# Output projection as seven block products instead of eight

**Trace summary.** How to read it: one execution, slowest core, us unless ns; L and a number is a source line. 1 busy time by engine, 2 the same in 40 slices (tenths; PEclk the granted TensorE clock), 3 DMA queues, 4 the chain that set the end, 5 groups by cost and what they waited for, 6 DMA issues and landing times. The chain is left out here.

```text
span 3390.7 us, 69362 instructions
## 1 busy us (share of the span) xinstructions
PE 3281.0 (97%) x22398; PEld 3026.4 (89%) x22398; DVE 2257.2 (67%) x6132; ACT 1763.5 (52%) x4307; POOL 1338.1 (39%) x2391
## 2 busy tenths in 40 slices
PE   7799999999899999999899999999999999999999
PEld 5688899987778888888899999999999998888878
DVE  6445644445478787788888888878888886323274
ACT  4323322233337788888666666666666665322222
POOL 0231100000017888888566666656666663100002
PEclk9899999999999999999999999999999999999999
DMA  5413422334645555556766666656666675533353
GB/s 207 136 58 71 127 82 80 86 105 144 208 143 184 173 170 175 185 175 207 244 219 221 213 221 220 220 186 216 217 221 219 213 231 189 173 106 102 114 184 103
DMA packets 448050, 571.93 MB, mean 169 GB/s; under 512 B 171657, under 2 KB 330185, under 8 KB 430794
## 3 DMA queue, kind: packets, MB, share of 16 engines
q1 hardware_dynamic: 427978, 429.08, 39.8%
q0 software_dynamic: 19712, 138.42, 11.6%
HBM read 394.60 MB, written 172.75 MB: 167 GB/s over the span
## 5 line engine op out<-in xcount | busy, mean ns | idle before, releaser
L2623 PE MATMUL l2a_x<-l2a_pt,l2a_V 128*128 128x128 f32 x4096 | 542.0, 275 | 0.8 <-DVE l2a_pn L2557 0.8
L2623 PEld LDWEIGHTS l2a_x<-l2a_pt,l2a_V 128*128 128x128 f32 x4096 | 498.6, 192 | 1.1 <-issue 1.1
L2535 DVE CUSTOM_DVE_ANT_0 l2a_sm<-l2a_s,l2a_B 128x544 f32<-128x544 f32 x512 | 370.2, 723 | 153.1 <-PE l2a_s L197 144.7
L2344 POOL CAST l2a_K<-cache 128x256 fp32r x768 | 306.9, 449 | 226.6 <-issue 226.6
L2489 ACT ACTIVATE l2a_p<-l2a_sm,l2a_st 128x544 f32<-128x544 f32 x512 | 379.8, 742 | 25.5 <-DVE l2a_st L2535 25.3
L2344 POOL CAST keys<-cache 128x256 fp32r x750 | 303.2, 451 | 175.2 <-issue 175.2
L2475 ACT ACTIVATE l2a_pt<-l2a_t 128x512 f32<-128x512 f32 x512 | 305.6, 597 | 102.1 <-PE l2a_t L2606 102.0
L2606 PE MATMUL l2a_t<-ident,l2a_p 128*128 128x128 f32 x2048 | 307.4, 273 | 5.2 <-ACT l2a_ao L2482 5.2
L2482 ACT ACTIVATE l2a_ao<-l2a_x 128x128 f32<-128x128 f32 x512 | 142.2, 278 | 279.7 <-PE l2a_x L2624 279.7
L2547 DVE TENSOR_SCALAR l2a_p<-l2a_p,l2a_st 128x512 f32<-128x512 f32 x512 | 270.7, 529 | 18.3
L197 PE MATMUL l2q_pa<-keys,cache 128*128 128x512 f32 (+1 forms) x1024 | 266.6, 342 | 3.4 <-DVE head L143 3.4
(11 more groups left out here) (855 smaller groups left out, 8592.3 us busy)
## 6 DMA issues: line engine op xcount, KB each, us to landing
s_qT<-l2q_qo SPq DMA_DIRECT2D x128, 512.0 KB, 2.8
head<-s_qT SPq DMA_DIRECT2D x64, 512.0 KB, 6.0
l2a_Q<-s_qT SPq DMA_DIRECT2D x64, 512.0 KB, 5.3
s_ao<-l2a_ao SPq DMA_DIRECT2D x64, 512.0 KB, 6.1
l2o_a<-s_ao SPq DMA_DIRECT2D x128, 256.0 KB, 3.0
s_kn<-l2q_ko SPq DMA_DIRECT2D x128, 128.0 KB, 2.9
head<-s_kn SPq DMA_DIRECT2D x32, 512.0 KB, 6.0
wqraw<-in_wqkv SPq DMA_DIRECT2D x32, 384.0 KB, 3.7
```

The source lines that it names most:

```text
L2344: e.tensor_copy(K[:, j:j + 1, :, :].rearrange("p a z n -> p a (z n)"), Kall[:, bass.ds(v, 1), :, :].rearrange("p a z n -> p a (z n)")).the ...
L2535: dve.tensor_tensor_reduce(out=smr[sc % 2][:, :], in0=ps_s[sc % 2][:, 224:768], in1=Br[g % 2][:, :], scale=-SCALE, scalar=3e38, op0=ALU.ad ...
L2623: pe.matmul(px[:, P:256], V[:, k * D + hg * P:k * D + hg * P + P], pt[:, k, :], start=k == 0, stop=False)
```

**Starting point.**

- median of 3 runs: 3390.24 us (3388.87 to 3394.83)
- the profiled execution: 3392.49 us, its span 3390.7 us
- TensorE busy: 3281.0 us (97%)
- VectorE, ScalarE, GpSimd busy: 67%, 52%, 39%
- DMA moved: 571.93 MB, 169 GB/s on average
- first mixture's tiles: about 920 to 995 us
- attention: to 2862 us
- output projection: 2870 to 3221 us, 1536 matmuls of 512 columns

**Computes.**

```python
o = jnp.einsum('bhqk,bkhd->bqhd', probs, v_all)
o = o.reshape(bsz, seqlen, HQ * D)
return jnp.einsum('bse,de->bsd', o, Wo)
...
x = x + _L1_ffn_ref(_L1_cond_ref(...), ...)   # its mixture runs as moe kind 1
x = x + _L2_ffn_ref(_L2_cond_ref(...), ...)   # the attention, then moe kind 2
```

**Patch.** The projection's 512 output rows, 4096 inner rows and 2048 tokens are each cut in two, and the four block products of each inner half become seven products in all (Winograd's form of Strassen's way): tokens are paired by sequence (even, odd), the inner halves are the halves of the heads. Each product is 256 x 2048 by 1024 tokens. Sums of weight blocks (four of 256 x 2048) are formed by GpSimd in the first mixture and stored to DRAM. Sums of attention's output blocks (four) are formed by GpSimd in attention, two sequences at a time, and are stored beside three of the four blocks themselves. The projection streams both operands in raw form, weights in 36 fetches of 0.5 MB, the operand in 28 parts of 2 MB in four buffers that take the place of the key cache; three of the parts are fetched in attention's last units. VectorE adds the products' results from PSUM into four output blocks in SBUF. The first and last product go through half of the tokens at a time. The second mixture's weights lie in the key cache's place too.

```diff
+        if kind == 1:
+            @block.gpsimd
+            def _(pool):
+                for k in range(16):
+                    a12, a22, a21, a11 = (wr[k][:, e, :] for e in range(4))
+                    s1, s2, s3, s4 = (ws[k][:, e, :] for e in range(4))
+                    pool.wait_ge(*wr.landed(k))
+                    if k >= 2:
+                        pool.wait_ge(*ws.landed(k - 2))
+                    pool.tensor_tensor(s1, a21, a22, ALU.add).then_inc(summed, 1)
+                    pool.tensor_tensor(s3, a11, a21, ALU.subtract).then_inc(summed, 1)
+                    pool.wait_ge(summed, 4 * k + 1)
+                    pool.tensor_tensor(s2, s1, a11, ALU.subtract).then_inc(summed, 1)
+                    pool.wait_ge(summed, 4 * k + 3)
+                    pool.tensor_tensor(s4, a12, s2, ALU.subtract).then_inc(summed, 1)
         @block.sync
         def _(sp):
+            def whole_weights(k):
+                if k >= 2:
+                    sp.wait_ge(summed, 4 * (k - 1))
+                sp.dma_start(wr[k][:, :, :], A["wo4"][:, :, k, :].rearrange("b p n -> p b n")).then_inc(wr.sem(k), 16)
+            def weight_sums(k):
+                sp.wait_ge(summed, 4 * k + 4)
+                sp.dma_start(S["wos"][:, :, k, :].rearrange("b p n -> p b n"), ws[k][:, :, :]).then_inc(ws.sem(k), 16)
...
+                if kind == 1:
+                    whole_weights(tt)
+                    if tt:
+                        weight_sums(tt - 1)
                 if tt == NT // 2:
                     before.clear(sp)
+            if kind == 1:
+                weight_sums(15)
...
+            def pair_at(k):
+                half, m = divmod(k, NB // 2)
+                return S["ao"][half, m // 2, :, :, m % 2, :]
+            def store_combos(k):
+                sp.wait_ge(combined, 4 * k + 4)
+                sp.dma_start(pair_at(k)[:, 3:7, :], combos[k][:, :, :]).then_inc(combos.sem(k), 16)
...
+                    sp.dma_start(pair_at(k)[:, 0:3, :], quads[k][:, 0:3, :]).then_inc(quads.sem(k), 16)
+                if pv is not None and pv % 8 == 2 and pv >= 8:
+                    store_combos(pv // 8 - 1)
...
+                        sp.dma_start(st0[:, :, :].rearrange("p (k a) n -> p k (a n)", k=8),
+                                     A["wo4"][3, :, 0:8, :]).then_inc(S["wo_in"], 16)
+                    if sc == U - 5:
+                        sp.wait_ge(pages_v, copied_v(G - 1))
+                        sp.wait_ge(pages_g, copied_g(G - 1))
+                        for q, last in enumerate((NB // 4, 3 * NB // 4, NB // 2)):
+                            for k in (last - 2, last - 1):
+                                sp.wait_ge(*quads.landed(k))
+                            S["parts"].fetch(sp, q)
+            store_combos(G // 2 - 1)
...
+            def combine(k):
+                b11, b21, b22, b12 = (quads[k][:, e, :] for e in range(4))
+                t1, t2, t3, t4 = (combos[k][:, e, :] for e in range(4))
+                pool.wait_ge(o_copied, 8 * k + 8)
+                if k:
+                    pool.wait_ge(*combos.landed(k - 1))
+                pool.tensor_tensor(t1, b12, b11, ALU.subtract).then_inc(combined, 1)
+                pool.tensor_tensor(t3, b22, b12, ALU.subtract).then_inc(combined, 1)
+                pool.wait_ge(combined, 4 * k + 1)
+                pool.tensor_tensor(t2, b22, t1, ALU.subtract).then_inc(combined, 1)
+                pool.wait_ge(combined, 4 * k + 3)
+                pool.tensor_tensor(t4, b21, t2, ALU.subtract).then_inc(combined, 1)
...
+                if hg == 2 and g % 2 and g >= 3:
+                    combine((g - 3) // 2)
...
+            combine(G // 2 - 1)
...
-                        act.wait_ge(*ao.landed(k - 2))
-                    act.activation(ao[k][:, hg, :, 32 * (g % 2):32 * (g % 2) + 32],
-                                   ps_x[pv % 2][:, P:256].rearrange("p (h s) -> p h s", h=4), ACT.Copy).then_inc(o_copied, 1)
+                        act.wait_ge(*quads.landed(k - 2))
+                        act.wait_ge(combined, 4 * (k - 1))
+                    act.activation(quads[k][:, (0, 1, 3, 2)[2 * (g % 2) + hg // 2], P * (hg % 2):P * (hg % 2) + P],
+                                   ps_x[pv % 2][:, P:256], ACT.Copy).then_inc(o_copied, 1)
...
+    def __init__(self, S, sems):
+        self.ao, self.sems = S["ao"], sems
+        self.bufs = [S["nc"].alloc_sbuf_tensor_at(f"part{i}", [P, 4096], F32, offset=S["cache_at"] + 16384 * i)[:, :] for i in range(4)]
+        self.keys = []
+        for p in range(7):
+            halves, cols = ((p, h, n) for h in range(2) for n in range(2)), ((p, h, n) for n in range(2) for h in range(2))
+            self.keys += cols if p in (0, 6) else halves
+        self.number = {k: q for q, k in enumerate(self.keys)}
+    def fetch(self, sp, q):
+        p, h, n = self.keys[q]
+        c = (0, 1, 4, 3, 5, 2, 6)[p]
+        sp.dma_start(self.bufs[q % 4].rearrange("p (k x) -> p k x", k=8),
+                     self.ao[h, 8 * n:8 * n + 8, :, c].rearrange("k p j x -> p k (j x)")).then_inc(self.sems[q % 4], 16)
...
+    weights_of = (("wo4", 3), ("wo4", 0), ("wos", 1), ("wos", 0), ("wos", 2), ("wos", 3), ("wo4", 1))
+    chain = (X, Y, X, Y, X, Y, X)
+    steps = []
+    for p in range(7):
+        if p in (0, 6):
+            steps += [(p, k, (n,)) for n in range(2) for k in range(16)]
+        else:
+            steps += [(p, k, (0, 1)) for k in range(16)]
...
+            def raw(u):
+                if 2 <= u < N // 4:
+                    p, k, _ = steps[4 * u]
+                    if u >= 2 + NA:
+                        sp.wait_ge(w_lo, 4 * (u - NA) + 4)
+                    home, c = weights_of[p]
+                    if home == "wos":
+                        for i in range(2):
+                            sp.wait_ge(*S["wos_stores"].landed(14 + i))
+                    sp.dma_start(raws[(u - 2) % NA].rearrange("p (k n) -> p k n", k=4),
+                                 (A if home == "wo4" else S)[home][c, :, k:k + 4, :]).then_inc(raw_in[(u - 2) % NA], 16)
...
+            for u in range(2, 2 + NA):
+                raw(u)
+            for k in (uses - 2, uses - 1):
+                sp.wait_ge(*before_q.landed(k))
+            parts.fetch(sp, 3)
+            sp.wait_ge(*before_c.landed(uses - 1))
...
+                if s >= 8 and s % 4 == 3:
+                    raw(s // 4 + NA)
+                for q in range(len(parts.keys) - 4):
+                    if last_step[q] == s:
+                        sp.wait_ge(b_lo, tile_at[s + 1])
+                        parts.fetch(sp, q + 4)
...
+                if s == N - 12:
+                    sp.wait_ge(finished, 4)
+                    sp.wait_ge(x_added, 10)
+                    store(1, 0)
+                    for z in (*d_sems[0], d_sems[1][0]):
+                        sp.wait_ge(z, 16)
+                    for t in range(3):
+                        sp.dma_start(dr[t][:, :].rearrange("p (k n) -> p k n", k=4),
+                                     rows_of(S["d"], 0, 4)[:, :, t * P:(t + 1) * P]).then_inc(dr.sem(t), 16)
+            sp.wait_ge(x_added, 12)
+            store(1, 1)
...
+            def high(s):
+                if s < N:
+                    p, k, ns = steps[s]
+                    raw_ready(act, s)
+                    if s >= 4:
+                        act.wait_ge(out_mm, s - 3)
+                    act.activation(wp[s % 4][0][:, :], raw_of(s), ACT.Copy).then_inc(w_hi, 1)
+                    for z, n in enumerate(ns):
+                        t = tile_at[s] + z
+                        q = parts.number[p, k // 8, n]
+                        act.wait_ge(*parts.landed(q))
+                        if t >= 6:
+                            act.wait_ge(out_mm, max(i for i in range(N) if tile_at[i] <= t - 6) + 1)
+                        act.activation(bp[t % 6][0][:, :].rearrange("p (b s) -> p b s", s=32), parts.tile(q, k % 8), ACT.Copy).then_inc(b_hi, 1)
...
+            high(0)
+            high(1)
+            for s in range(N):
+                high(s + 2)
...
+            def low(s):
+                if s < N:
+                    p, k, ns = steps[s]
+                    dve.wait_ge(w_hi, s + 1)
+                    low_part(dve, sl(wp[s % 4], S_, S_), raw_of(s)).then_inc(w_lo, 1)
+                    for z, n in enumerate(ns):
+                        t = tile_at[s] + z
+                        dve.wait_ge(b_hi, t + 1)
+                        low_part(dve, [y[:, :].rearrange("p (b s) -> p b s", s=32) for y in bp[t % 6]],
+                                 parts.tile(parts.number[p, k // 8, n], k % 8)).then_inc(b_lo, 1)
...
+            def add(p, m, n, e):
+                c11, c12, c21, c22 = out(0, m, n, 0), out(0, m, n, 1), out(1, m, n, 0), out(1, m, n, 1)
+                at = 2 * n + m + 1
+                dve.wait_ge(out_mm, e + 1)
+                if p == 1:
+                    dve.wait_ge(x_copied, at)
```

(215 more changed lines are left out.)

82 lines of the change are left out of this document (21 added, 61 removed).

**After the run.** The kernel needs nearly the same time, 0.2% less.

With the change the kernel takes 3385.22 us (median of 20 runs, 3380.22 to 3388.78), against 3391.09 us before: ratio 0.998, 95% interval 0.9974 to 0.9987, 5.9 us or 0.17% less. One of the 20 runs of the kernel before took 12285.0 us, which a median hardly feels. The profiled execution took 3381.99 us, its span 3380.2 us, 3.2 us under that median; between the two traces 10.5 us are gained.

What follows compares the result with a forecast made beforehand. TensorE was taken to bound the kernel in the output projection; -43 (matmuls) - 4 (early fetches) + 4 (stalls) + 15 (first mixture) + 5 (its end) = -23 us, giving 3367 us, range 3345 to 3388 us 8 times in 10.

Steps and rivals of the forecast that it cites:

- within 0.2%: Whole kernel: the outcome of a time within 0.2% of the kernel before, given a chance of 0.10.
- 192 matmuls fewer at 0.226 us: Output projection: 192 of 1536 matmuls of the same shape leave TensorE's path, 43 us less.
- The 4 us of stalls: Projection: stalls where products end and sums begin, 4 us more.
- the streamed operand hides: Projection: 71 MB in about 303 us, 234 GB/s at about 0.71 of the DMA engines, expected to be hidden.
- the first mixture costs 15 us: First mixture: 30.1 MB need 90 us at the full rate of about 334 GB/s, against its 75 us; 15 us more.
- its end 5 us more: First mixture's end: SyncE waits for the last sums before the next stage's fetches, 5 us more.
- attention would cost nothing: Attention: GpSimd's four sums per two sequences take 3.1 us in every 21.6 us; TensorE stays the bound, no cost.
- the way to a slower kernel: Attention: 200 us of sums hold up GpSimd's page copies or VectorE, 50 us reach TensorE; 3417 us; slower: chance 0.12.
- The spacing that was reckoned with: Attention: GpSimd gets four 128x256 sums per two sequences, 3.1 us of work in every 21.6 us.
- fetching operands ahead would win 4 us: Between attention's last matmul and the projection's first: early fetches of operand tiles take about 4 of 9 us away.

**Why the prediction was right in its direction and wrong in its size.**

Forecast was 3367 us, 23 less than before; measured were 3385.2 us, 5.9 less (10.5 less in the traces). The time lies inside the range that was given, 3345 to 3388 us; the gain of 0.17% is the outcome "within 0.2%", which had been given a chance of 0.10.

The main cause of the small gain: the projection became 46 us shorter, and three costs outside it took 38 us back. The largest, 20.8 us, is in the first mixture and at its end, where weight blocks are fetched and their sums formed and stored: with all of that left out, and whole blocks read in place of the sums, the kernel took 3361.5 us, 24 us less than the change, and the next stage's first matmul came at 997.4 instead of 1020.7 us (998.5 before). This cost had been forecast, with 20 us; the other two, 5.0 us in attention and 12.2 us at its end, had been put at nothing and at a gain of 4, and there the forecast failed.

- That 192 matmuls fewer at 0.226 us bring 43 us was right. The 4 us of stalls that were set against it didn't come, and 3 us more were won at the projection's start: before, TensorE had waited 4.3 us for its first tile, and from 2870 to 2876 us its granted clock was 0.50, the lower level of 1.2 GHz, and its matmuls came 0.43 us apart; with the change it is 1.00 from the first matmul on, and they are 0.23 us apart. So 46.4 us came out.
- That the streamed operand hides at 234 GB/s and a DMA share of 0.71 was right: 242 GB/s at 0.68, TensorE 100 of 100 us busy.
- That the first mixture costs 15 us, as its queue would be full at 334 GB/s, and its end 5 us more, came out in the sum, 20.8 us, but that was luck: the mechanism was another. With the same bytes, but the sums formed on one column of 256 only, the queue moved 359 GB/s at a share of 1.04, and the tiles took 72.9 us, no more than before. With the full sums they took 79.1 us, 6.2 more: GpSimd's sums slow VectorE (875 instead of 684 ns for the sum with the bias), and TensorE waits for VectorE 5.5 us instead of 0.7. The other 14.6 us, not 5, lie behind the last tile, where the stage waits for the last sums; 7.9 of them are there with sums of one column too, as SyncE issues the last fetch of weights only after the last tile's store, and the other 6.7 are the time of the full sums.
- That attention would cost nothing, with TensorE as its bound, failed: its units 0 to 448 take 5.0 us more. With GpSimd's sums on one column 4.0 of them went; the last 1.0 stays open. GpSimd's sums slow VectorE's instructions on SBUF (498 to 711 ns for the mask of 544 columns), and its wait for scores falls from 116 to 43 us in 1000; TensorE's weight loads are then busy 989.9 of 1000 us instead of 994.1, though which of its waits grew is not seen. This mechanism had been named as the way to a slower kernel, with 50 us; it cost a tenth of that here, and 6.2 us in the mixture, where it hadn't been thought of. The Trainium skill, SBUF — State Buffer, section Who interferes with whom, says that GpSimd shares a pair of SBUF ports with VectorE, that `tensor_scalar` can take it in its two-port mode, and that the later of the two is blocked for a whole instruction; the trace agrees, 498, 711 and 498 ns with no sums, full sums and sums of one column. The spacing that was reckoned with, a group of sums in every 21.6 us, is 19.1 us in the trace before (1069.9 us for 448 units, eight to a group); that changes little.
- That fetching operands ahead would win 4 us between attention and the projection failed with the opposite sign: 12.2 us lost. With attention's 5 us these steps are 21 us off, more than the error of 12.5 us in the traces; the projection's 7 us more and the 3.4 us won behind the projection go the other way. 6 MB were put into SyncE's queue in front of loads and stores that attention's end still needed, at a DMA share of 0.99. Issued behind the last loads, they held up a store of sums instead, and the loss stayed (167.6 us for the stretch, 167.0 with the change, 154.8 before); with one part of 2 MB ahead the stretch shrank by 10 us, to 156.6 us. But the kernel took 3383.5 us then, not clearly less than with the change, as the load of the second mixture's gate weights now stood behind the other parts and the projection took 313.2 us instead of 304.5. The Trainium skill, DMA: Bandwidth & Descriptors, section Two DMAs through the same engine are not ordered, says that within one queue of one DMA engine descriptors start in order; the trace agrees, 16 KB loads issued after the 6 MB were waited for 8.3 us, and those issued ahead of them not at all.

Open: whether one part ahead gains its 10 us once the load of the gate weights comes later. In the trace that load is the wait that took it back (7.7 us of ScalarE, 6.6 of TensorE, and a lower clock behind it), but a later load was not tried. The gain by the medians is 5 us smaller than by the two traces; over the traces the mixture's first sum begins between 921.2 and 926.3 us and the stretch behind the projection takes 164.6 to 168.7 us in the changed kernels, so either can make up for that.

**What to carry to other kernels.**

Work that is moved off the bottleneck lands in stages with their own limits: cost it there by the slack of each engine, by which engines it slows, and above all by when the stage can be left, since a side job's last round holds every engine at a stage's end. A full queue by itself cost the mixture's tiles nothing here; at attention's end, 4 of 6 MB fetched ahead cost 10 us, so ask what is issued behind a prefetch and who waits for that. When a wait has been taken away, look for the next one before counting the gain; here it moved twice.

**What the runs showed of the hardware.**

With the DMA share at 1.0 or just above, 10 us windows of the projection's start, with the change and with its parts fetched later, moved 372 to 408 GB/s, above the 334 GB/s that had been taken as full from 177 GB/s at a share of 0.53. A full queue also holds the engine that issues: one DMA instruction of SyncE took 7.56 us instead of 0.38. In the first mixture, beside GpSimd's sums of 256 columns, VectorE's sum of two SBUF operands took 875 ns instead of 684, and its sum with one operand in PSUM 678 ns in both kernels.
